# Masks, rank tables and mixing weights copied on chip by ScalarE instead of loaded by DMA; zero products and a new load order at the start

### What is the reference?

```
x = x + attention(x, kv_pool, block_table, kv_lens)   # 8 query heads, 4 kv heads, window 256
x = x + einsum('bct,bcd->bdt', x, weights[subjects])  # 8 subjects, 64 x 64
x = x + x @ W_base.T + ((x @ Wt.T) @ A[a2].T) @ B[a2].T @ Wp.T * scaling[a2]
x = x + x @ W.T + ((x @ A3[a3].T) @ B3[a3].T) * scalings[a3]   # rank 16 each
```

### What was edited?

The two DRAM tables of rank factors and the one of mixing matrices go. All shifted masks are loaded once into the tile `mtab`, and for each block ScalarE copies the part at the block's offset (`mask_of`). ScalarE also copies the rank factors from the tables that are on chip already (`rank_tables`, now called once per sequence, in two places) and the mixing matrices from `w1tab`, which is now held on both halves of the partitions (`mixing`). Each of these copies reads its offset into a register of ScalarE first. At the start the first quarter of the first tile of tokens is a load of its own, followed by the first quarter of the weights; the table `const` is loaded second on ScalarE's queue instead of fourth; and TensorE multiplies zeros three times before its first real product.

```diff
@@ sync
-            sp.dma_start(xt_s[0][:], xt[0]).then_inc(l_xt[0], 16)
-            for c in range(C):
+            sp.dma_start(xt_s[0][:, 0], xt[0, :, 0]).then_inc(S["l_first"], 16)
+            sp.dma_start(wkv_s[:, 0], wkv[:, 0]).then_inc(l_wkv[0], 16)
+            sp.dma_start(xt_s[0][:, 1:], xt[0, :, 1:]).then_inc(l_xt[0], 16)
+            for c in range(1, C):
                 sp.dma_start(wkv_s[:, c], wkv[:, c]).then_inc(l_wkv[c], 16)
...
-            def load_mask(b):
-                after(sp, S["negs_ready"], 4 * (b - 2))
-                o = sp.value_load(offi[0:1, b:b + 1], min_val=0, max_val=SHIFT)
-                sp.dma_start(mask[b % 3][:], masks[:, bass.ds(o, WK)]).then_inc(l_mask[b % 3], 16)
...
-                    for l, tab, a in ((0, ttab2, a2), (1, ttab3, a3)):
-                        sp.dma_start(tsel[i][:, 2 * u + l].rearrange("p v r c -> p (v r c)"),
-                                     tab[bass.ds(a, 1)].rearrange("a p r c -> (a p) (r c)")).then_inc(l_sel[i], 16)
...
-                after(sp, S["l1_mm"], t - 1)
-                for u in range(2):
-                    s = sp.value_load(subj_s[0:1, 2 * t + u:2 * t + u + 1], min_val=0, max_val=7)
-                    h = slice(64 * u, 64 * u + 64)
-                    sp.dma_start(w1i[i][h, h], wtab[bass.ds(s, 1)].rearrange("a c n -> (a c) n")).then_inc(l_w1[i], 16)
@@ scalar
             act.dma_start(kvc[:, 0:1], kvl.rearrange("(b a) -> b a", a=1)).then_inc(S["l_kvc"], 16)
+            act.dma_start(cst[0][:], const).then_inc(S["l_const"], 16)
             act.dma_start(cst[1][:], constf).then_inc(S["l_few"], 16)
             act.dma_start(kvb[:], kvl.partition_broadcast(128)).then_inc(S["l_kv"], 16)
-            act.dma_start(cst[0][:], const).then_inc(S["l_const"], 16)
...
-            act.dma_start(w1tab[:], w1.rearrange("s c d -> c s d")).then_inc(S["l_w1tab"], 16)
+            for h in range(2):
+                act.dma_start(w1tab[64 * h:64 * h + 64], w1.rearrange("s c d -> c s d")).then_inc(S["l_w1tab"], 16)
+            act.dma_start(mtab[:], masks).then_inc(S["l_masks"], 16)
...
-            def rank_tables(t):
-
-                act.wait_ge(l_sel[t % 2], 192 * (t // 2 + 1))
+            def mask_of(b):
+
+                o = act.value_load(offi[0:1, b:b + 1], min_val=0, max_val=SHIFT)
+                after(act, S["negs_ready"], 4 * (b - 1))
+                A.activation(mask[b % 2][:], mtab[:, bass.ds(o, WK)], ACT.Copy).then_inc(S["mask_ready"], 1)
+
+            def rank_tables(t, u):
+
+                a2 = act.value_load(ad2_s[0:1, 2 * t + u:2 * t + u + 1], min_val=0, max_val=NE2 - 1)
+                a3 = act.value_load(ad3_s[0:1, 2 * t + u:2 * t + u + 1], min_val=0, max_val=NE3 - 1)
                 after(act, S["z_mm"], t)
-                for v in range(2):
-                    A.activation(t_s[:, :, v], tsel[t % 2][:, :, v].rearrange("p k r c -> p c k r"), ACT.Copy).then_inc(S["t_ready"], 1)
+                for l, tab, a in ((0, t2tab, a2), (1, t3tab, a3)):
+                    A.activation(t_s[:, :, :, 2 * u + l], tab[:, bass.ds(a, 1)].rearrange("p a v r c -> p c (a v) r"),
+                                 ACT.Copy).then_inc(S["t_ready"], 1)
+
+            def mixing(t, u):
+
+                s = act.value_load(subj_s[0:1, 2 * t + u:2 * t + u + 1], min_val=0, max_val=7)
+                after(act, S["l1_mm"], t - 1)
+                h = slice(64 * u, 64 * u + 64)
+                A.activation(w1i[t % 2][h, h], w1tab[h, bass.ds(s, 1)].rearrange("p a n -> p (a n)"), ACT.Copy).then_inc(S["w1_ready"], 1)
...
                     probs_ev(k, 0)
+                    if t >= 1:
+                        rank_tables(t - 1, 0)
                     if k > 0 and t + 1 < TILES:
                         query_square(t + 1)
                     probs_ev(k, 1)
+                    if n + 1 < NB:
+                        mask_of(n + 1)
                     exps(n, 0)
...
                     if t >= 1:
-                        rank_tables(t - 1)
+                        rank_tables(t - 1, 1)
...
                     if n < NB:
+                        mask_of(n + 1)
                         exps(n, 0)
                     probs_ev(k, 2)
                     probs_ev(k, 3)
+                    for u in range(2):
+                        mixing(t, u)
                     if t >= 1:
                         ranks_cross(t - 1)
@@ vector
+            V.memset(sq[:], 0.0).then_inc(S["warm"], 1)
             dve.wait_ge(S["l_kvc"], 16)
...
@@ tensor
+            pe.wait_ge(S["warm"], 1)
+            zeros = sq[:].rearrange("p h d -> p (h d)")
+            for i in range(WARM):
+                mm(gb[:], zeros[:, 0:128], zeros, start=True, stop=True)
             for n in range(4):
                 key_tile(n)
```

More of the change, by code:

```diff
@@ L26 @@
 WIN_COLS = 32 * WS
+WARM = 3
 TABLE_ROWS = NB * NSLOT + WS - WS + 4
@@ L91, in build @@
         utab3 = nc.dram_tensor("utab3", [NE3, 2, RANK, 512], f32).ap()
-        ttab2 = nc.dram_tensor("ttab2", [NE2, 128, 2 * RANK, C], f32).ap()
-        ttab3 = nc.dram_tensor("ttab3", [NE3, 128, 2 * RANK, C], f32).ap()
-        wtab = nc.dram_tensor("wtab", [8, NT, NT], f32).ap()
         cst = [sb("cst", [128, NCONST[0]]), sb("cst_few", [NB, NCONST[1]])]
@@ L109, in build @@
         t3tab = sb("t3tab", [128, NE3, 2, RANK, C], f32r)
-        w1tab = sb("w1tab", [NT, 8, 64])
+        w1tab = sb("w1tab", [128, 8, 64])
+        mtab = sb("mtab", [128, WK + SHIFT])
         windows = sb("windows", [128, 4 * CH * 512])
@@ L205, in build @@
         kt_s = [[sb(f"kt_{w}{p}", [128, WK], f32r) for p in range(2)] for w in ("hi", "lo")]
-        mask = [sb(f"mask{i}", [128, WK]) for i in range(3)]
+        mask = [sb(f"mask{i}", [128, WK]) for i in range(2)]
         ot_s = [sb(f"ot_{w}", [128, 4, 128], f32r) for w in ("hi", "lo")]
@@ L221, in build @@
         z_hi = sb("z_hi", [128, 128], f32r)
-        tsel = [sb(f"tsel{i}", [128, 4, 2, RANK, C]) for i in range(2)]
         t_s = sb("t_s", [128, C, 2, 4, RANK], f32r)
@@ L235, in build @@
         gb = bank[7]
-        names = """l_const l_few l_kvc l_kv l_ad l_scale l_table l_wbn l_w3 l_low l_wt l_wpt l_low3 l_w1tab
+        names = """l_first warm l_const l_few l_kvc l_kv l_ad l_scale l_table l_wbn l_w3 l_low l_wt l_wpt l_low3 l_w1tab l_masks
             set_dve zeroed row0_stored slot_ready blk_ready blkd_ready blkrow_mm blkrow_ev covered same_ready later_ready
@@ L244, in build @@
             kt_mm kt_hi kt_lo s_mm negs_ready exp_done rinv_ready norm_done pt_mm pt_ev pv_mm ot_hi ot_lo
-            wo_mm x1_ready l1_mm x2_hi x2_lo t_ready z_mm z_cross z_sum z_all z_hi z_lo out_mm xo_ready""".split()
+            wo_mm x1_ready mask_ready w1_ready l1_mm x2_hi x2_lo t_ready z_mm z_cross z_sum z_all z_hi z_lo out_mm xo_ready""".split()
         S = {n: sem(n) for n in names}
@@ L249, in build @@
         l_xt = [sem(f"l_xt{i}") for i in range(4)]
-        l_mask = [sem(f"l_mask{i}") for i in range(3)]
-        l_w1 = [sem(f"l_w1{i}") for i in range(2)]
         l_sel = [sem(f"l_sel{i}") for i in range(2)]
@@ L366, in load_tile @@
                 for u in range(2):
-                    a2 = sp.value_load(ad2_s[0:1, 2 * t + u:2 * t + u + 1], min_val=0, max_val=NE2 - 1)
                     a3 = sp.value_load(ad3_s[0:1, 2 * t + u:2 * t + u + 1], min_val=0, max_val=NE3 - 1)
                     a23 = sp.value_load(pair_s[0:1, 2 * t + u:2 * t + u + 1], min_val=0, max_val=NE2 * NE3 - 1)
-                    for l, tab, a in ((0, ttab2, a2), (1, ttab3, a3)):
-                        sp.dma_start(tsel[i][:, 2 * u + l].rearrange("p v r c -> p (v r c)"),
-                                     tab[bass.ds(a, 1)].rearrange("a p r c -> (a p) (r c)")).then_inc(l_sel[i], 16)
                     for l, tab, a in ((0, utab2, a23), (1, utab3, a3)):
@@ L392, in _ @@
                 sp.wait_ge(kv_stored[i], 32 * (PAIRS // 2))
[L393 to L400, removed]
             for h, done, part_ in ((0, "b3_hi", b3_hi), (1, "b3_lo", b3_lo)):
@@ L408, in _ @@
                 sp.dma_start(utab2[8 * j:8 * j + 8, 1], u2c[j]).then_inc(S["u2_stored"], 16)
-            sp.wait_ge(S["u_stored"], 16 * 5)
+            sp.wait_ge(S["u_stored"], 16 * 2)
             sp.wait_ge(S["wo_lo"], C)
@@ L413, in _ @@
                 t = k // 2
-                if k + 3 < NB:
-                    load_mask(k + 3)
                 if k % 2 == 0:
@@ L654, in _ @@
             keys_ev(0)
+            act.wait_ge(S["l_masks"], 16)
+            act.wait_ge(S["meta_ready"], 2)
+            for i in range(2):
+                act.wait_ge(kv_stored[i], 32 * (PAIRS // 2))
+                mask_of(i)
             for g in range(G):
@@ L717, in _ @@
             attn_high(TILES - 1)
-            rank_tables(TILES - 1)
+            for u in range(2):
+                rank_tables(TILES - 1, u)
             mixed_high(TILES - 1)
@@ L845, in _ @@
             V.tensor_copy(pair_s[:], adf[:, 2, :]).then_inc(S["meta_ready"], 1)
```

(23 more changed lines are left out.)

### What does the profiler show before the change?

One profiled execution on the slowest core, in us unless ns is written; L12 is line 12 of the kernel. 1 busy time (PEld: TensorE's weight loads), 2 busy tenths in 40 slices (PEclk: granted clock), 3 DMA queues, 4 the chain that ended last, 5 costly groups with the idle time before them and its releaser, 6 DMA issues.

```text
span 459.8 us, 10300 instructions
## 1 busy us (share of the span) xinstructions
PE 429.4 (93%) x2867; PEld 314.6 (68%) x2867; DVE 331.9 (72%) x936; ACT 258.2 (56%) x686; POOL 268.7 (58%) x240
## 2 busy tenths in 40 slices
PE   5989997979789999999999999999999999999996
PEld 1434444735568778787787878777878778787774
DVE  2998896456858686778777696868777877869632
ACT  1331223333557585858576666758585857666752
POOL 3478277760457676676757675766767676765000
PEclk9999999889989999999999999999999999999999
DMA  7759976734354744635454646555454545454121
GB/s 219 230 189 305 285 239 216 180 115 131 110 162 124 208 132 141 161 118 151 133 161 117 171 124 178 148 143 160 130 156 124 155 121 148 113 149 124 38 59 46
DMA packets 57854, 70.31 MB, mean 153 GB/s; under 512 B 19940, under 2 KB 34148, under 8 KB 57798
## 3 DMA queue, kind: packets, MB, share of 16 engines
q1 hardware_dynamic: 41136, 47.23, 34.4%
q0 software_dynamic: 15456, 22.08, 18.0%
q10 hardware_dynamic: 1206, 0.35, 0.4%
HBM read 79.59 MB, written 11.93 MB: 199 GB/s over the span
## 4 chain that ended last, share of the span: by engine, by line
PE 39%; DVE 16%; ACT 9%; issue 7%; DVEq 1%; ACTq 0%
PE bank L1064 10%; PE bank L1238 10%; ACT prob L594 5%; PE bank L1213 5%; PE bank L1193 4%; PE bank L1201 4%; DVE kt_lo L892 3%; DVE t L856 2%; DVE prob L935 2%; ACT sq L576 2%; DVE qt_lo L892 2%; DVE ss L861 2%; DVE wbn_late L944 2%; PE bank L1245 2%; PE bank L1179 2%
## 5 line engine op out<-in xcount | busy, mean ns | idle before, releaser
L480 POOL DMA_INDIRECT windows<-newkv,idx_all x96 | 105.3, 1097 | 59.8 <-DMA windows<-kvrows_dram,idx_all 38.1
L480 POOL DMA_INDIRECT windows<-kvrows_dram,idx_all x96 | 96.8, 1008 | 34.2 <-issue 28.9
L594 ACT ACTIVATE prob<-prob,negmax 128x336 f32<-128x336 f32 x128 | 72.3, 568 | 64.5 <-DVE negmax L925 64.5
L453 POOL TENSOR_TENSOR rstd<-ms,half 128x8 f32<-128x8 f32 x24 | 46.4, 1932 | 47.2 <-DVE ms L863 28.1
L1077 PE MATMUL bank<-wkv_s,xt_s 128*128 128x512 f32 x128 | 58.8, 615 | 7.4 <-DMA wkv_s<-wkv_dram 5.5
L925 DVE CUSTOM_DVE_ANT_0 prob<-bank,mask 128x336 f32<-128x336 f32 x128 | 57.1, 502 | 2.2 <-issue 1.8
L600 ACT ACTIVATE wbn_late<-bank 112x384 f32<-112x384 f32 x128 | 56.9, 487 | 1.2 <-PE bank L1201 1.1
L1201 PE MATMUL bank<-cst,prob 128*112 128x128 f32 x384 | 56.6, 277 | 0.0
L1077 PEld LDWEIGHTS bank<-wkv_s,xt_s 128*128 128x128 f32 x128 | 24.4, 195 | 39.6 <-issue 36.9
L1213 PE MATMUL bank<-wbn_late,windows 112*64 112x128 f32 x768 | 49.4, 277 | 1.2 <-ACT wbn_late L600 1.1
L1213 PEld LDWEIGHTS bank<-wbn_late,windows 112*64 112x64 f32 x768 | 41.2, 137 | 13.0 <-issue 11.3
(11 more groups left out here) (188 smaller groups left out, 878.7 us busy)
## 6 DMA issues: line engine op xcount, KB each, us to landing
xt_s<-xt_dram SPq DMA_DIRECT2D x32, 256.0 KB, 4.7
mask<-masks_dram SPq DMA_DIRECT2D x32, 168.0 KB, 3.9
newkv<-kvo SPq DMA_DIRECT2D x16, 256.0 KB, 3.7
tsel<-ttab SPq DMA_DIRECT2D x64, 64.0 KB
usel<-utab SPq DMA_DIRECT2D x128, 32.0 KB
stage<-xtok_dram SPq DMA_DIRECT2D x16, 256.0 KB, 3.7
out_dram<-w_late SPq DMA_DIRECT2D x16, 256.0 KB, 2.3
windows<-kvrows_dram,idx_all POOLq DMA_INDIRECT x96, 4.1
```

The lines of the kernel that those rows point to most:

```text
L453: P.tensor_tensor(rstd[i][:], ms[:], half[:], ALU.pow).then_inc(S[w + "_rstd"], 1)
L480: P.indirect_dma_start(kv_s[b % 4][:, c, :], None, newkv if new else kvrows, bass.IndirectOffsetOnAxis(ap=idx_all[:, new * CH + c, b:b + 1 ...
L594: A.activation(pr, pr, ACT.Exp, bias=negmax[:, g:g + 1], scale=-1.0, accum_out=psum_p[b % 2][:, g:g + 1]).then_inc(S["exp_done"], 1)
```

### What were the times without the change?

| | before |
|---|---|
| median of 3 runs (lowest, highest) | 462.73 us (462.19 to 463.22) |
| profiled execution: time, span | 461.71 us, 459.8 us |
| busy over the span: TensorE, VectorE, ScalarE, GpSimd | 429.4, 331.9, 258.2, 268.7 us |
| moved by DMA | 70.31 MB |
| mask loads | 32 of 168 KB |
| table loads `tsel` | 64 of 64 KB |

### What happened to the run time?

New time over old: 1.0125, so slower.

The changed kernel takes 467.74 us (median of 10 runs, 465.51 to 470.87), against 462.38 us (median of 10) for the kernel before in the same session: 1.0125 times as long, interval 1.0091 to 1.0159, or 5.4 us more. The profiled execution took 468.07 us, with a span of 466.1 us.

What follows compares the result with a forecast made beforehand. The prediction took TensorE as the bound, busy 282.01 of 290 us from 150 to 440 us. From 462.7 us, less 0.5 for the start, plus 2.5 for the mixing copies, it reached 464.7 us, range 459.0 to 469.0.

Steps and rivals of the forecast that it cites:

- The direction: Whole kernel: slower, with chance 0.47, against 0.37 for faster and 0.16 for the same.
- the path by which they cost time: Odd block on ScalarE: mixing copies delay the crosswise ranks, then the output eviction, which gates the next queries; about 0.2 us per tile.
- the spare time: ScalarE behind the mixing copies: 0.63 us of idle before ot_hi, then some 0.3 us at the output eviction.
- The removed loads: DMA from 150 to 440 us: traffic saved is off the path; about 8 us is all they could give back there.
- The start: Start-up: an earlier first tile only lengthens TensorE's wait for VectorE; constants and lengths together sooner give 0.5 us.
- Masks and rank tables fit into ScalarE's idle time: Before ScalarE's exponential: a mask's register load of 0.63 us plus about 0.45 for the copy fit 1.18 us of idle.
- The mixing copies, 0.2 us per tile for 14 tiles: ScalarE before the crosswise ranks, without idle: 1.8 us, some 0.7 overlapped; about 0.2 us left on 14 tiles, +2.5 us.
- The price of 0.63 us for a register load: Read on SyncE's queue between the table loads: three register loads take 1.88 us, 0.63 each; applied to ScalarE's copies.

### Why was the prediction right, and where its sizes were off?

The forecast was 464.7 us, slower by 2.0 us, in the range 459 to 469. Measured were 467.74 us, slower by 5.4 us. The direction and the part that causes it, the mixing copies, were right; the path by which they cost time was another, and the cost per tile was taken too small. That the direction came out is in part luck. The forecast put the copies at 1.1 us and the spare time at 0.63 + 0.3 us; both were too large, and the errors partly cancel. With the 0.75 us that the copies really take, its own sum leaves no loss per tile, and it would have said 462.2 us.

**Main cause.** In every odd block (the second sequence of a tile) ScalarE copies two mixing matrices between the last probability eviction and the crosswise ranks, where it has no idle time. That takes 0.75 us. It delays the last exponential, then VectorE's scaling behind it, then xq_lo, the low part of the next queries' input, which stands behind that scaling in VectorE's program; and TensorE starts the queries with it. There were 0.43 us to spare; in the tile that was followed through, another 0.14 us was lost, half in the queries products behind the wait and half in VectorE's scaling. So a tile grows from 21.32 to 21.76 us. In the profiled executions twelve such tiles lose 5.3 us and the two ahead of them 1.6, while the start gives back 0.7. With the same two copies moved to the even block, ahead of the mask copy, a tile took 21.36 us and the kernel 462.5 us; with xq_lo made ahead of the scaling, and ScalarE left as changed, 21.35 us and 459.3 us. The mixing copies alone, added to the old kernel, made it 1.0% slower (5.0 us), with 21.70 us per tile.

**The removed loads give nothing that shows.** Said: DMA traffic is off the path, since TensorE waits for no mask or table. This held: 10.7 MB less are moved, and with the mixing copies out of the way a tile takes 21.36 us, no less than before. That is the lighter traffic and ScalarE's other copies together; no run has either alone.

**The start.** Said: 0.5 us, as VectorE's chain of work on the rotation tables and not the first matmul sets the fifth key tile. In the two profiles that chain starts at 7.86 instead of 9.11 us, the fifth key tile 1.44 us earlier, and 0.76 us of this lasts. With the start changed alone the timed runs gave more, 2.4 us (0.9 to 4.1). The term was too small, and its full size isn't explained by the traces. Nor do the parts add up: -2.4 for the start and +5.0 for the mixing copies make +2.6 us, the whole change +5.4; the intervals are wide enough to hold the difference, and it stays open.

**Masks and rank tables fit into ScalarE's idle time.** This held for the tile: after the mask copy in the odd block 0.65 us of idle remained, and with the mixing copies elsewhere the tile grew by 0.04 us only. It was not tested alone, though. With the start, the masks and the rank tables changed and the mixing copies in the even block the kernel took 462.5 us, with the start alone changed 460.9; in the profiles the twelve tiles make 0.5 us of that and the first two 1.1. The Trainium skill, "ScalarE: Activation LUTs", section "Rules for kernel authors", gives about 0.3 us, with the bias as a pointer operand, plus 0.83 ns per element for an activation. By that, an estimate, the mask copy would take 0.58 us and a mixing copy 0.35; the traces have 0.485 and 0.25 us for these copies without a bias, somewhat less.

**The mixing copies, 0.2 us per tile for 14 tiles: the step that was mis-sized.** Their own cost was put at 1.8 us less 0.7 overlapped, so 1.1 us; it is 0.75, because the first register load is hidden entirely behind the evictions and the second shows 0.23 us. The price of 0.63 us for a register load, read from a gap between transfers that SyncE issues, was too high: in ScalarE's idle stretch successive copies with one load between them start 0.65 to 0.68 us apart, the copy of 0.25 us included. The Trainium skill, "DMA: Bandwidth & Descriptors", section "Latency and other measured facts", gives a floor of about 600 ns for a `tensor_load`. The traces list these register loads as TENSOR_LOAD, with a median of 0.27 to 0.28 us on SyncE and on ScalarE and 0.15 us of register work behind each; that is less than the floor, and the measurement decides.

The spare time was the larger error. The prediction counted 0.63 us of idle and 0.3 us more ahead of the output eviction, which frees the bank of the queries; the 0.3 us stands in none of the rows that it names, and 1.1 - 0.63 - 0.3 = 0.17 us on 14 tiles is 2.4 us, its 0.2 us would be 2.8, where it wrote 2.5. On that path the idle time did absorb the delay: ot_hi, the eviction behind the idle time, started only 0.15 us later, and the output eviction ended 0.54 us before the queries began (0.14 us in the old kernel). With xq_lo made earlier the queries didn't wait, although ScalarE's evictions came as late. The delay took another way, through the exponentials to xq_lo, with 0.43 us to spare, so that 0.44 us per tile were lost instead of 0.2.

**The first two tiles were left out.** The loss was forecast for 14 tiles, but these two grew by 0.92 and 0.69 us, more than the others. In the first the old kernel already had no time to spare: TensorE waited 1.79 us for xq_lo ahead of the third queries.

### What carries over to other kernels?

Work moved to an engine that is 56% busy is free only where that engine stands idle: look at the stretch in which it will run, and at each consumer further down that waits for the engine's later instructions. Spare time has to be read at every one of these consumers, and the smallest counts; here it was hidden in the program order of a third engine (xq_lo behind a scaling that it doesn't need). When such a delay shows, moving the copies to an idle stretch and taking the consumer out of the chain both mend it: here 462.5 and 459.3 us instead of 467.7.

### What did the runs show of the hardware?

TensorE's granted clock fell after some waits. In the old and in the changed kernel the queries products that follow the waits of 1.79 and 2.00 us for xq_lo took 0.39 us at first and then up to 0.63 us each. The granted clock over 131 to 137 us is 0.72 (before, then after), a mean of the two levels; over 133 to 136 us of the old kernel it is 0.50, the lower one, 1.2 GHz:

```profile
131.00:137.00 6.00, 5.57 (x25) 4.27 (x27) 2.49 (x6) 1.48 (x4) 3.02 (x4) 0.72 0.68 174
```

```profile
131.00:137.00 6.00, 5.37 (x21) 4.23 (x23) 2.10 (x5) 1.95 (x6) 2.17 (x3) 0.72 0.49 147
```

With xq_lo made earlier the wait there was 0.63 us, and the clock stayed at 1.00, the upper level, 2.4 GHz:

```profile
129.00:137.00 8.00, 7.37 (x43) 5.77 (x44) 6.24 (x17) 4.54 (x12) 4.73 (x5) 1.00 0.58 163
```

Twelve queries products took 4.0 us in that stretch of the old kernel (131.44 to 135.45), and 2.84 us a tile later. But a wait of this length isn't enough to explain the fall. With the mixing copies in the even block TensorE waited 1.97 us for xq_lo, up to 132.69 us, and the clock stayed at 1.00 all the same:

```profile
131.00:137.00 6.00, 4.31 (x27) 3.48 (x27) 3.61 (x8) 3.31 (x9) 4.17 (x4) 1.00 0.56 146
```

In that kernel it had fallen earlier, to 0.51 over 121 to 124.5 us, behind a wait of 2.2 us. In the profiles with the mixing copies alone and with the start alone it fell behind the waits of 2.0 and 1.8 us for xq_lo (0.50 over 137 to 140 and over 134 to 137 us). So of five executions with such a wait four lost clock there and one didn't; what decides it these rows don't show.

At the very start the column of the granted clock says 1.00 from 0 to 10 us in both kernels. But that isn't a reading throughout: the first entry for the clock, at the upper level, is at 10.07 us in the old kernel's trace and at 5.97 us in the changed kernel's. Ahead of it products are slow. The first five matmul records of the old kernel took 4.60 us (5.53 to 10.13), 0.92 each, and from there on one started every 0.43 us. In the changed kernel most of the six records of the products of zeros started 0.85 us apart (5.07 us for all six), and the first two real ones behind them, from 6.36 us, 0.43 us apart. So in this execution the products of zeros took the slow time on themselves, before the first real product.
